# Attention maxima as pairs of 64-row products on the two halves of TensorE, on eight cores

### What is the reference?

```python
q = jnp.einsum('bnd,hkd->bnhk', rx, query_proj)
k = jnp.einsum('bmd,dk->bmk', rx, key_proj)
attn = jax.nn.softmax(jnp.einsum('bnhk,bmk->bnhm', q, k), axis=-1)
v = jnp.einsum('bmd,dv->bmv', rx, value_proj)
o = jnp.einsum('bnhm,bmv->bnhv', attn, v)
result = jnp.einsum('bnhv,dhv->bnd', o, out_proj)
```

### What was edited?

From the third subunit on, the eight maxima products of a subunit become four pairs. The first of a pair multiplies rounded queries by the first half of the rounded keys on rows 0 to 63; the second multiplies the same queries, of which rows 64 to 127 hold a copy, by the second half of the rounded keys on rows 64 to 127. For that, one transfer copies the second half of the rounded keys to partitions 64 to 127 of a tile that is idle until late. The low part of the keys no longer enters these maxima. A pair first waits until both banks of the ring are free. A step now has one pair; before, the eight products stood 2, 3, 1 and 2 to a step. VectorE's joining of the columns moves behind the low part and the last reduction of its step.

```diff
--- before.py
+++ after.py
@@ -101,6 +101,7 @@
         pf = sb("pf", [P, 2, N])
         ph, pl = sb("ph", [P, 2, N], F32R), sb("pl", [P, 2, N], F32R)
         oth, otl = sb("oth", [P, CT, N], F32R), sb("otl", [P, CT, N], F32R)
+        kc = oth[:, CT - 1, HALF:N]
         osum = sb("osum", [P, 2, HALF])
         rbc = sb("rbc", [P, 2, HALF])
         onorm = sb("onorm", [P, HALF])
@@ -203,7 +204,7 @@
         kv_made, k_hi, k_lo, kb_done, kv_kept = (sem(n) for n in ("kv_made", "k_hi", "k_lo", "kb_done", "kv_kept"))
         v_turned, v_hi, v_lo = sem("v_turned"), sem("v_hi"), sem("v_lo")
         ring_made, max_read = sem("ring_made"), sem("max_read")
-        k_lo_pool = sem("k_lo_pool")
+        k_lo_pool, keys_spread = sem("k_lo_pool"), sem("keys_spread")
         q0_hi, q0_lo = sem("q0_hi"), sem("q0_lo")
         q_hi, q_lo = sem("q_hi"), sem("q_lo")
         q_kept, v_kept = sem("q_kept"), sem("v_kept")
@@ -234,7 +235,7 @@
                 return [(1, n) for n in ((2, 3, 4), (5,), (6, 7))[k]]
             if k == 3:
                 return [(s + 2, n) for n in (0, 1) if s + 2 < SUBS]
-            return [(s + 1, n) for n in ((2, 3), (4, 5, 6), (7,))[k] if s + 1 < SUBS]
+            return [(s + 1, n) for n in ((2, 3), (4, 5), (6, 7))[k] if s + 1 < SUBS]
 
         def ahead_early(s, k):
 
@@ -319,10 +320,10 @@
                 return t[rows, (s // 2) % 2, s % 2, :]
             return t[rows, (s // 2) % 2, :, (s % 2) * BLK:(s % 2 + 1) * BLK]
 
-        def max_queries(s, t):
+        def max_queries(s, t, rows=slice(0, P)):
             if s < BROKEN:
-                return qa[:, (s // 2) % 2, s % 2, t::QT]
-            return qa[:, (s // 2) % 2, t // 2, (s % 2) * BLK + t % 2:(s % 2 + 1) * BLK:2]
+                return qa[rows, (s // 2) % 2, s % 2, t::QT]
+            return qa[rows, (s // 2) % 2, t // 2, (s % 2) * BLK + t % 2:(s % 2 + 1) * BLK:2]
 
         def half(j):
             return slice(j * HALF, (j + 1) * HALF)
@@ -421,6 +422,8 @@
                                  ).then_inc(ql_spread, 16)
 
             max_to_row(0)
+            sp.wait_ge(k_hi, 2)
+            sp.dma_start(kc[KD:P].bitcast(F32), ka[0:KD, half(1)].bitcast(F32)).then_inc(keys_spread, 16)
             spread_queries_high(1)
             spread_queries_low(1)
             for s in range(SUBS + 1):
@@ -471,6 +474,7 @@
             for a in range(2):
                 sp.wait_ge(q_spread[a], (UNITS - 1) * 32)
             sp.wait_ge(ql_spread, (UNITS - 1) * 32)
+            sp.wait_ge(keys_spread, 16)
 
         @block.gpsimd
         def _(pool):
@@ -919,6 +923,21 @@
                 t, j = max_tile(s, n)
                 pe.matmul(ring_bank(item), max_queries(s, t),
                           ka[:, half(j)], start=True, stop=True).then_inc(ring_made, 1)
+
+            def max_pair(s, n):
+
+                ring_bank_free(("max", s, n))
+                ring_bank_free(("max", s, n + 1))
+                if (s, n) == (2, 0):
+                    pe.wait_ge(keys_spread, 16)
+                if n == 0:
+                    for a in range(2) if s == BROKEN else (s % 2,):
+                        pe.wait_ge(q_spread[a], s // 2 * 32)
+                t, _ = max_tile(s, n)
+                pe.matmul(ring_bank(("max", s, n)), max_queries(s, t, slice(0, KD)), ka[0:KD, half(0)],
+                          start=True, stop=True).then_inc(ring_made, 1)
+                pe.matmul(ring_bank(("max", s, n + 1)), max_queries(s, t, slice(KD, P)), kc[KD:P],
+                          start=True, stop=True).then_inc(ring_made, 1)
 
             def scores(g, i):
                 s, m = g // STEPS, 2 * (g % STEPS) + i
@@ -1141,14 +1160,22 @@
                         max_scores(*ahead.pop(0))
                     for i in range(2):
                         scores(1, i)
+                pairs = ahead and ahead[0][0] >= 2
                 if ahead and ahead_early(s, k):
-                    max_scores(*ahead.pop(0))
+                    if pairs:
+                        max_pair(*ahead.pop(0))
+                        ahead.pop(0)
+                    else:
+                        max_scores(*ahead.pop(0))
                 if g == LAG:
                     pe.wait_ge(v_lo, 1)
                 for i in range(2):
                     if g >= LAG:
                         outputs(g - LAG, i)
-                    if ahead and (i == 1 or k != 0):
+                    if ahead and pairs:
+                        max_pair(*ahead.pop(0))
+                        ahead.pop(0)
+                    elif ahead and (i == 1 or k != 0):
                         max_scores(*ahead.pop(0))
                 while ahead:
                     max_scores(*ahead.pop(0))
@@ -1446,8 +1473,6 @@
                     ahead = ahead_tiles(s, k)
                     if ahead and ahead_early(s, k):
                         reduce_max(*ahead.pop(0))
-                    if 1 <= s < SUBS - 1 and k == 2:
-                        join_max(s + 1)
                     if 1 <= g <= G:
                         low(g - 1)
                     if k == 3 and 1 <= s <= BROKEN:
@@ -1458,6 +1483,8 @@
                         dve.reciprocal(rect[:, t % 2, :], sumt[:, t % 2, :]).then_inc(rec_done, 1)
                     for item in ahead:
                         reduce_max(*item)
+                    if 1 <= s < SUBS - 1 and k == 2:
+                        join_max(s + 1)
                     if (s, k) == (0, 2):
                         join_max(1)
                     if (s, k) == (0, 1):
```

### What does the profiler show before the change?

How to read it: one execution, slowest core, us unless ns; L and a number is a source line. 1 busy time by engine, 2 the same in 40 slices (tenths; PEclk the granted TensorE clock), 3 DMA queues, 4 the chain that set the end, 5 groups by cost and what they waited for, 6 DMA issues and landing times.

```text
span 275.9 us, 3699 instructions; the slowest of 8 cores (274.9 to 275.9 us)
## 1 busy us (share of the span) xinstructions
PE 268.0 (97%) x1191; PEld 220.4 (80%) x1191; DVE 209.2 (76%) x351; ACT 176.0 (64%) x225; POOL 172.8 (63%) x152
## 2 busy tenths in 40 slices
PE   7999999999999999999999999999999999999993
PEld 6777778888788888888888888888888887777881
DVE  3778797978859758986898589587667795878883
ACT  2559677886767757785867577574456598423640
POOL 4774377899967965763776476656364289714423
PEclk9999999999999999999999999999999999999998
DMA  6770400062114205030511232050100000000026
GB/s 180 214 263 2 114 1 1 4 134 27 31 31 105 56 2 128 9 58 0 135 11 51 54 80 23 1 134 1 21 1 0 19 3 19 0 0 0 5 76 228
DMA packets 14723, 15.34 MB, mean 56 GB/s; under 512 B 8048, under 2 KB 8304, under 8 KB 14704
## 3 DMA queue, kind: packets, MB, share of 16 engines
q1 hardware_dynamic: 14560, 14.85, 22.1%
q10 hardware_dynamic: 144, 0.26, 0.3%
HBM read 7.41 MB, written 2.13 MB: 35 GB/s over the span
## 4 chain that ended last, share of the span: by engine, by line
PE 92%; DVE 4%; issue 1%; DMA 1%; ACT 0%; POOL 0%; DVEq 0%
PE st L938 10%; PE st L931 10%; PE ob L953 10%; PE ob L957 10%; PE ob L954 10%; PE ring L920 10%; PE ring L295 4%; PE ring L296 4%; PE ring L297 4%; PE st L999 3%; DVE nmax L1357 1%; DVE pl L1285 1%; PE st L295 1%; DMA qb<-nmax 1%; PE st L296 1%
## 5 line engine op out<-in xcount | busy, mean ns | idle before, releaser
L589 POOL TENSOR_TENSOR pl<-pf,ph 128x512 fp32r<-128x512 f32 x64 | 85.9, 1345 | 57.9 <-ACT ph L757 55.4
L1357 DVE TENSOR_REDUCE nmax<-ring 128x1 f32<-128x512 f32 x120 | 80.1, 683 | 21.0 <-PE ring L920 20.2
L757 ACT ACTIVATE ph<-st 128x1024 fp32r<-128x1024 f32 x64 | 65.7, 1026 | 32.7 <-PE ob L957 32.7
L754 ACT ACTIVATE pf<-st 128x1024 f32<-128x1024 f32 x64 | 65.8, 1028 | 19.7 <-PE st L938 12.2
L1285 DVE TENSOR_TENSOR pl<-pf,ph 128x512 fp32r<-128x512 f32 x64 | 64.4, 1007 | 1.6 <-ACT ph L757 0.9
L938 PE MATMUL st<-qb,kb 65*128 65x512 f32 x128 | 51.0, 398 | 0.1
L931 PE MATMUL st<-qa,ka 128*128 128x512 f32 x128 | 51.1, 399 | 0.0
L957 PE MATMUL ob<-pl,v 128*128 128x512 f32 x128 | 50.5, 395 | 0.2 <-DVE pl L1285 0.2
L953 PE MATMUL ob<-ph,v 128*128 128x512 f32 x128 | 50.6, 395 | 0.0
L954 PE MATMUL ob<-ph,v 128*128 128x512 f32 x128 | 50.2, 392 | 0.0
L920 PE MATMUL ring<-ka,qa 128*128 128x512 f32 x120 | 47.9, 402 | 0.2 <-DVE nmax L1357 0.2
(11 more groups left out here) (265 smaller groups left out, 386.0 us busy)
## 6 DMA issues: line engine op xcount, KB each, us to landing
qa<-qs SPq DMA_DIRECT2D x28, 128.0 KB, 2.9
qb<-qs SPq DMA_DIRECT2D x14, 128.0 KB, 2.5
rbc<-bounce SPq DMA_DIRECT2D x14, 128.0 KB, 3.2
out<-x SPq DMA_DIRECT2D x7, 256.0 KB, 2.8
x<-x SPq DMA_DIRECT2D x3, 512.0 KB, 7.1
wo_raw<-out_w SPq DMA_DIRECT2D x4, 256.0 KB, 4.6
wo_raw<-query_w SPq DMA_DIRECT2D x1, 768.0 KB, 4.5
core_raw<-core_w SPq DMA_DIRECT2D x1, 576.0 KB, 6.0
```

Of the source, the lines that this page charges most:

```text
L589: pool.tensor_tensor(pl[:, g % 2, cols], pf[:, g % 2, cols], ph[:, g % 2, cols].bitcast(F32), ALU.subtract).then_inc(low_pool, 1)
L754: act.activation(pf[:, g % 2, :], scores, ACT.Exp).then_inc(exp_full, 1)
L757: act.activation(ph[:, g % 2, :], scores, ACT.Exp).then_inc(exp_hi, 1)
L1357: dve.tensor_reduce(nmax2[:, t, j:j + 1], ring_bank(item), AX.X, ALU.max, negate=True).then_inc(max_read, 1)
```

### How fast was the old version?

| what | us |
|---|---|
| median of 3 runs (277.56 to 280.43) | 277.93 |
| the profiled execution's own time | 277.61 |
| its span, slowest of 8 cores | 275.9 |
| PE (TensorE products) busy in that span | 268.0 (97%) |
| DVE (VectorE) busy | 209.2 (76%) |
| ACT (ScalarE) busy | 176.0 (64%) |
| POOL (GpSimd) busy | 172.8 (63%) |

### What happened to the run time?

Slower: a run takes 11.2% more time than it did.

The changed kernel takes 309.5 us (median of 4 runs, 308.4 to 310.7), the kernel before 277.75 us (median of 4 runs); the ratio is 1.112 (1.107 to 1.117). It is 31.8 us slower.

What follows compares the result with a forecast made beforehand. The prediction took TensorE to bound this stretch. Pairing saved next to nothing, against 3.5 us of waits for the row of maxima and small waits behind query products: 2 to 3 us longer, 280.5 us, range 271 to 290.

Steps and rivals of the forecast that it cites:

- loop through VectorE: VectorE's reduction, low part, second reduction (2.37 us) plus the product (about 0.4 us): 2.8 us per step, as long as before.
- the row of maxima that the scores need: Joining some 1.7 us later delays the next subunit's scores perhaps 0.5 us in seven subunits: 3.5 us.
- The low part between the reductions: VectorE's 1.01 us low part between two 0.68 us reductions; a shorter TensorE step would be waited away.
- The price of a pair: On TensorE, a pair of 64-row products costs about 0.45 us and saves next to nothing.
- the switch to 64 rows: On TensorE around each pair, estimated from transposes at 0.10 us in and 0.11 us out.
- bad tail: Full drain with exposed weight loads on TensorE: 0.3 us more per pair, near 294 us; no separate chance given.
- Whether the halves work at once: Both array halves running at once, with no other cost, would save 0.23 us per pair, 12.9 us over 56 pairs.
- The waits behind query products: Small waits expected where a pair follows a query product; no size given.

### Why the prediction had the direction right and the size wrong

The forecast was 280.5 us, 271 to 290, slower at 0.48; measured were 309.5 us against 277.75 us. The change is 31.8 us slower for two reasons that overlap. One is the order of the work around the pairs: taken away alone, it gave back 13.3 us. The other is the array form, a single pair of 64-row products between full ones: its pairs cost 15.2 us more than full products, and taken away after the order it gave back 11.3 us.

**The order around the pairs, by a little the larger cause.** The joining of the maxima stands behind the low part and a reduction; its row goes out later on the transfer queue, the sums of the softmax go out behind it, VectorE's reciprocal waits for these sums (10.3 us in the profile, 0.8 us before), and one or both reductions of the step stand behind the reciprocal. TensorE then finds the banks full and waits up to 1.2 us at the start of every second subunit, and after some of these waits the granted clock fell from 2.4 to 1.2 GHz for a few microseconds. With the reciprocal behind the reductions and nothing else changed, the kernel took 298.9 us; with the reductions and the joining ahead of the low part as well, 296.2 us. With both products back on all 128 rows but this order kept, it still took 309.25 us. So this order alone, with the clock that it costs, makes the kernel as slow as it is. That the late joining is what makes the sums late is read from the queue's timeline; no run put the joining back alone.

**The prediction's loop through VectorE** had the right kind of cause and missed its longest link. It counted reduction, low part, reduction and product, 2.8 us to a step, and saw the joining come 1.7 us late, but charged that only to the row of maxima that the scores need. It put 3.5 us there, and this was the only term that made its sum slower; measured were three such waits, 0.8 us in all, on the slowest core. So the direction owes much to luck: the term that gave it was a quarter of its size, and the slowdown came from others. The link that mattered was another transfer behind the row on the same queue, and the reciprocal that waits for it ahead of the reductions: 10.6 us, the clock that followed included. The low part between the reductions, by which the prediction held a step as long as it was, came to 2.7 us (298.9 to 296.2 us, together with the earlier joining); with a pair at 0.75 us a step of TensorE takes 10 x 0.23 + 0.75 = 3.05 us, longer than this loop.

**The price of a pair** was mis-sized. The prediction put the switch to 64 rows at 0.10 us in and 0.11 us out, from transposes in the trace before, and both are as predicted: 0.33 us pass into a pair and 0.33 us behind the first full product after it, where full products follow each other at 0.23 us, the pitch. It added one pitch and had 0.45 us for a pair. Measured were 0.75 us, because a load of weights, which between full products runs under the product ahead of it, lies bare at the pair: it starts together with the pair, and the next full product starts 0.55 us later. With neighbouring queries as weights that fell to 0.43 us, by the 0.12 us by which the load is shorter. All pairs cost 41.0 us, the 112 full products 25.8 us. With the reductions and the joining first and the reciprocal behind, full rows instead of pairs took the time from 296.2 to 284.8 us, 11.3 us. Of the rest of the 15.2 us, 2.3 us are second products that start late behind a wait with full rows too. The prediction named bare loads only as its bad tail, with 0.3 us for a pair, and that 0.3 us became the ordinary case.

The Trainium skill, in "TensorEngine Tiling (Array Packing)", section "Key Properties", says that changing the tiling mode drains TensorE and that different tiles can load and multiply in parallel. The trace fits both: 0.10 us on the way in and a bare load, and both halves starting within 0.01 us.

**Whether the halves work at once** the trace before could not show; the prediction's price of one pitch for a pair took it for granted, and they do. With both products on the same rows 0 to 63 the 0.55 us became 0.78 us, one pitch more. The parallel work is real; it saves 0.23 us to a pair, and the two switches with the bare load cost about 0.5 us.

**The waits behind query products** were called small and had no number. They are 0.57 us in five places. What is left of the slowdown with full rows and the better order, 284.8 us against 278.65 us for the kernel before that ran with it, is mostly the rule that both banks are free first: 4.7 us of late first products and 2.3 us of late second ones.

**Clock.** The prediction had no term for it. A stretch at 1.2 GHz cost about 1.7 us; in the profiled execution each core had one or two of them in the attention. With the reciprocal behind the reductions seven of eight cores had none, and pairs that had to wait started about 5 us late in all instead of 10.9 to 12.4 us. So of the 10.6 us that this move gave back, about 7 us are the wait itself, and up to 3.4 us are clock.

The parts don't add. Taking away the 64-row form alone gave nothing (309.25 us), while in the repaired order it gave 11.3 us. At a clock of 0.994 full rows were 3 to 6 us faster in the old order, since the waits in front of pairs stayed and the second products came late behind them; the slowest core had six stretches at 1.2 GHz instead of two and lost even that.

### What carries over to other kernels?

A single pair of half-size products between full ones does not pay here, though the two run at once: it costs two switches of 0.1 us and a bare load of 0.2 to 0.3 us, more than the 0.23 us it saves. Several pairs side by side would share the switches; no run tried that. When an operation is moved back on one engine, follow everything that is queued behind its result, on the transfer queue and again on the engine that waits for it; a small operation that waits for a transfer belongs behind the work that feeds the bottleneck engine, as the reciprocal did here, for 10.6 us. And if a repair of one cause gives nothing, try it again with the other cause taken away before it is dismissed.

### What was not expected of the hardware?

Reading every fourth query instead of neighbours makes a load of 128 columns last 0.305 us instead of 0.19 us, and every second one costs nothing (0.19 us). Between full products that wait for nothing the load of 0.31 us does not show: they keep the pitch of 0.23 us. With 64 rows, two products of 512 columns on different rows of the array started within 0.01 us of each other. Behind some waits of about 1.2 us, and not all of them, the granted clock fell to 1.2 GHz for a few microseconds, and products then stood 0.43 us apart instead of 0.23 us; with the reductions and the joining first, where no pair waited longer than 0.6 us, no core had such a stretch in the attention.
